# Rotated queries from three products a pair: the swapped rope product is replaced by DMA copies, and DMA places all query and key rows

**Trace summary.** The page is one execution under the profiler, slowest core; times in us unless marked ns, Lnnn a source line. Parts: engine busy times, 40 slices in busy tenths (PEclk is TensorE's granted clock), DMA queues, the critical chain, the costliest instruction groups (busy, mean ns, idle before and its releaser), DMA issues.

```text
span 475.1 us, 7577 instructions
## 1 busy us (share of the span) xinstructions
PE 426.1 (90%) x2810; PEld 222.1 (47%) x2810; DVE 307.1 (65%) x607; ACT 227.7 (48%) x352; POOL 197.4 (42%) x205
## 2 busy tenths in 40 slices
PE   0977797894989999999998999999999999999991
PEld 0533342331445434445344355555566666665561
DVE  5297549353698416885249899856577765576654
ACT  2555541543434565445655256645443455444440
POOL 3267573225451167241465523423134432244325
PEclk9998989997999999999999899999999999999998
DMA  9943050000110101000111111000000000000001
GB/s 213 207 102 81 12 128 23 1 22 1 29 39 4 43 22 24 22 23 2 46 23 36 32 44 46 24 1 0 1 2 0 1 1 1 1 11 12 22 1 45
DMA packets 27316, 16.09 MB, mean 34 GB/s; under 512 B 14096, under 2 KB 26128, under 8 KB 27280
## 3 DMA queue, kind: packets, MB, share of 16 engines
q1 hardware_dynamic: 22608, 14.29, 12.4%
q10 hardware_dynamic: 4672, 1.31, 1.5%
HBM read 8.26 MB, written 1.05 MB: 20 GB/s over the span
## 4 chain that ended last, share of the span: by engine, by line
PE 68%; DVE 20%; ACT 4%; issue 4%; POOL 2%; DMA 1%; POOLq 0%; SPq 0%; DVEq 0%; ACTq 0%
PE PS L862 16%; PE PS L864 15%; PE PS L866 15%; DVE MXB L1326 8%; PE PS L1038 6%; PE PS L972 4%; PE PS L1006 3%; ACT PT L753 2%; PE PS L943 2%; DVE RAW L1387 2%; DMA X<-in_L_attn_x_dram 1%; PE PS L1085 1%; DVE BITS L1391 1%; DVE STG L1318 1%; PE PS L891 1%
## 5 line engine op out<-in xcount | busy, mean ns | idle before, releaser
L753 ACT ACTIVATE PT<-PS,nrm 128x1024 f32<-128x1024 f32 (+3 forms) x96 | 86.3, 901 | 109.0 <-PE PS L1025 81.4
L1326 DVE TENSOR_REDUCE MXB<-PS 128x1 f32<-128x512 f32 (+3 forms) x152 | 91.4, 655 | 20.9 <-PE PS L978 11.5
L631 POOL TENSOR_TENSOR QQ<-PT,QQ 128x512 f16<-128x512 f32 x32 | 37.0, 1156 | 86.1 <-ACT QQ L853 86.1
L972 PE MATMUL PS<-KK,QQ 128*128 128x512 f16 (+3 forms) x192 | 53.1, 337 | 15.3 <-issue 6.2
L862 PE MATMUL PS<-QQ,KK 128*128 128x512 f16 (+3 forms) x192 | 63.7, 332 | 0.0
L864 PE MATMUL PS<-QQ,KK 128*128 128x512 f16 (+3 forms) x192 | 63.2, 329 | 0.0
L866 PE MATMUL PS<-QQ,KK 128*128 128x512 f16 (+3 forms) x192 | 63.0, 328 | 0.0
L544 POOL TENSOR_TENSOR QQ<-STG,QQ 128x512 f16<-128x512 f32 x32 | 36.3, 1157 | 33.5 <-ACT QQ L726 33.5
L839 ACT ACTIVATE PT<-PS,SM 128x512 f32<-128x512 f32 x32 | 22.0, 688 | 58.7 <-PE PS L866 58.7
L562 POOL TENSOR_TENSOR DQ<-RAW,SG 128x1024 f32<-128x1024 f16 x12 | 23.0, 1913 | 46.2 <-DVE RAW L1396 40.3
L1038 PE MATMUL PS<-PT,V 128*17 128x512 f32 (+3 forms) x384 | 41.7, 508 | 0.0
(11 more groups left out here) (192 smaller groups left out, 894.9 us busy)
## 6 DMA issues: line engine op xcount, KB each, us to landing
KK<-KST SPq DMA_DIRECT2D x32, 128.0 KB, 2.4
X<-in_L_attn_x_dram SPq DMA_DIRECT2D x2, 512.0 KB, 5.5
RAW<-L_ffn_gate_W_packed_dram SPq DMA_DIRECT2D x4, 256.0 KB, 3.6
KK<-KR SPq DMA_DIRECT2D x8, 128.0 KB, 2.4
KK<-KR SPq DMA_DIRECT2D x4, 256.0 KB, 4.2
RAW<-n_L_ffn_up_W_packed_dram SPq DMA_DIRECT2D x4, 256.0 KB, 2.9
RAW<-L_ffn_down_W_packed_dram SPq DMA_DIRECT2D x4, 256.0 KB, 2.7
out_dram<-X SPq DMA_DIRECT2D x8, 128.0 KB, 1.7
```

The lines of the kernel that those rows point to most:

```text
L631: nc.gpsimd.tensor_tensor(IH[:, k % 3, 1, :], itr[:, k % 2, :], IH[:, k % 3, 0, :], ALU.subtract).then_inc(m_lo, 1)
L753: nc.scalar.activation(PT[:, k % 2, 2 * p:2 * p + 2, 0:w], PS[:, 2 * p:2 * p + 2, 0:w], ACT.Exp, scale=ESC).then_inc(s_ex, 1)
L972: mm = nc.tensor.matmul(PS[:, b, w * i:w * i + w], QQ[:, n % 3, h0 + i, 0, 128 * s:128 * s + 128], KK[:, g % 2, h0 + i, 0, k0:k1], start=( ...
L1326: V_.tensor_reduce(MXB[:, n % 2, part, s, h0:h0 + nh], bank(aux_bank("unit", u), nh * (k1 - k0)).rearrange("p (h t) -> p h t", h=nh), AX.X ...
```

**Timings so far.**

| what | value |
|---|---|
| time, median of 3 runs | 475.82 us (475.25 to 477.11) |
| profiled execution: time, span of the core, granted clock | 476.89 us, 475.1 us, 0.978 |
| TensorE (PE) busy | 426.1 us, 90% |
| VectorE (DVE) busy | 307.1 us, 65% |
| ScalarE (ACT) busy | 227.7 us, 48% |
| GpSimd (POOL) busy | 197.4 us, 42% |
| chain that ended last, by engine | PE 68%, DVE 20%, ACT 4%, issue 4%, POOL 2%, DMA 1% |
| PE busy, 0 to 20 us / 20 to 40 / 40 to 60 / 60 to 80 | 8.9 / 14.9 / 16.0 / 17.0 us |
| PE busy, 110 to 400 us | 277.3 of 290 us |

**Computes.**

```python
# attention, x: [1, 1024, 256], 16 heads; the rope parts rotate even/odd pairs of columns
c_kv   = x @ W_dkv                                  # [1024, 128]
x_dq   = x @ W_dq                                   # [1024, 128]
k_rope = apply_rope(x @ W_kr, cos, sin)             # [1024, 64], shared by all heads
q_nope = einsum('bsk,hkc->bhsc', x_dq, W_qc)        # 64 columns a head
q_rope = apply_rope(einsum('bsk,hkr->bhsr', x_dq, W_qr), cos, sin)   # 64 columns a head
k_nope = einsum('bsk,hkc->bhsc', c_kv, W_uk)
v      = einsum('bsk,hkd->bhsd', c_kv, W_uv)        # 16 columns a head
score  = q_nope @ k_nope^T + q_rope @ k_rope^T      # causal
out    = softmax(score / sqrt(16)) @ v @ W_o
# apply_rope: r0 = x0*cos - x1*sin, r1 = x0*sin + x1*cos for each pair (x0, x1)
# MLP, width 2048, weights from a table of 16 values times a scale for 32 codes
inter  = gelu_tanh(x @ Wg^T) * (x @ Wu^T)
out    = inter @ Wd^T
x = x + layernorm(attn(layernorm(x))); x = x + layernorm(mlp(layernorm(x)))
```

**Change tried.** A pair of heads gets three jobs: K (keys), R (the rope columns of both heads, 128 columns) and N (the other columns of both heads). The rope product with swapped halves is no longer made from weights of its own: from pair 4 on VectorE multiplies R by the sine table into a staging tile, four DMAs exchange its blocks of 32 rows, and GpSimd subtracts it; for pairs 0 to 3 TensorE makes S from the same weights in four pieces of 32 columns each. R and N are split into QR and QN, and DMAs copy their rows to QQ, whose heads now all have rope rows on partitions 0 to 63. For the first pairs the high parts are copied ahead of the low ones. The key rope of both halves is made at once, one half on each half of the partitions. The opening and all lists of steps are ordered anew; the norms of the weights are taken in two steps, the tables are loaded in another order, and the first codes of the MLP are loaded at step 10.

```diff
-        WQ = WP[:, 0:4096].rearrange("p (s h c) -> p s h c", s=2, h=H)
-        WSW = WP[:, 4096:6144].rearrange("p (s q c) -> p s q c", s=2, q=PR)
-        WUK = WP[:, 6144:8192].rearrange("p (s q c) -> p s q c", s=2, q=PR)
+
+
+        WR = WP[:, 0:2048].rearrange("p (s q c) -> p s q c", s=2, q=PR)
+        WN = WP[:, 2048:4096].rearrange("p (s q c) -> p s q c", s=2, q=PR)
+        WUK = WP[:, 4096:6144].rearrange("p (s q c) -> p s q c", s=2, q=PR)
+        QR = WP[:, 6144:8192].rearrange("p (a s t) -> p a s t", a=2, s=2)
 
...
-        KINDS = "KABS"
...
+        KINDS = "KRN"
+        SWAPS = 4
+        LOAD_STEP = 10
...
+        EARLY = [("R", 2), ("S", 2), ("N", 2)]
+        FIRST_JOBS = [("K", 0), ("K", 1), ("R", 0), ("S", 0), ("R", 1), ("S", 1), ("N", 0), ("N", 1),
+                      ("K", 2), ("K", 3)] + EARLY
+        STEP_JOBS = [[] for t in range(4 * NQ)]
+        for j, t in enumerate(JOB_STEPS):
+            m, kind = j // 3, KINDS[j % 3]
+            if (kind, m) not in FIRST_JOBS:
+                STEP_JOBS[t].append((kind, m))
+                if kind == "R" and m < SWAPS:
+                    STEP_JOBS[t].append(("S", m))
+        JOB_ORDER = FIRST_JOBS + [j for jobs in STEP_JOBS for j in jobs]
+
...
-            def rope_rows(buf, i, cols):
-
-                for e in range(2):
-                    r = slice(64 * e, 64 * e + 64)
-                    for p in range(2):
-                        sp.dma_start(KK[r, buf, 2 * p + e, :, cols], KR[r, :, cols])\
-                            .then_inc(ld_kr[i], 16)
-
-            def place_keys(m):
+            def rope_rows(buf, hf, part, done):
+
+                for i in range(part.start, part.stop):
+                    sp.dma_start(KK[0:64, buf, :, i, 512 * hf:512 * hf + 512],
+                                 KR[64 * hf:64 * hf + 64, i, :].unsqueeze(1)
+                                 .broadcast_to([64, HG, 512])).then_inc(done, 16)
+
+            def key_rows(m, part, done):
 
                 n, p = divmod(m, 2)
                 g, hf = divmod(n, 2)
+                for e in range(2):
+                    sp.dma_start(KK[64:128, g % 2, 2 * p + e, part, 512 * hf:512 * hf + 512],
+                                 KST[64 * e:64 * e + 64, m % 3, part, :]).then_inc(done, 16)
+
+            def place_keys(m):
+
+                n, p = divmod(m, 2)
                 sp.wait_ge(s_klo, m + 1)
                 if m >= 2:
                     sp.wait_ge(ld_k[m % 2], 32 * (m // 2))
                 if n >= 3 and p == 0:
                     sp.wait_ge(s_sc, 2 * (LAST[n - 3] + 1))
+                key_rows(m, BOTH, ld_k[p])
+
+            def swap(m):
+
+                sp.wait_ge(s_rs, m + 1)
+                if m >= 2:
+                    sp.wait_ge(s_rot, m - 1)
+                if m >= SWAPS + 2:
+                    sp.wait_ge(ld_sw[m % 2], 64 * ((m - SWAPS) // 2))
+                for r in range(4):
+                    o = r ^ 1
+                    sp.dma_start(STG[32 * o:32 * o + 32, 4 + m % 2, :],
+                                 STG[32 * r:32 * r + 32, 2 + m % 2, :]).then_inc(ld_sw[m % 2], 16)
+
+            def query_rows(m, src, row, part, done):
+
+                n, p = divmod(m, 2)
                 for e in range(2):
-                    r = slice(64 - 64 * e, 128 - 64 * e)
-                    sp.dma_start(KK[r, g % 2, 2 * p + e, :, 512 * hf:512 * hf + 512],
-                                 KST[r, m % 3, :, :]).then_inc(ld_k[m % 2], 16)
-
-            load_codes(0)
-            load_codes(1)
-            sp.wait_ge(s_plo, 3)
-            rope_rows(0, 0, slice(0, 512))
-            place_keys(0)
-            place_keys(1)
+                    sp.dma_start(QQ[row:row + 64, n % 3, 2 * p + e, part, :],
+                                 src[64 * e:64 * e + 64, m % 2, part, :]).then_inc(done, 16)
+
+            def place_queries(m):
+
+                n, p = divmod(m, 2)
+                part = LO if m < SWAPS else BOTH
+                if m >= 2:
+                    sp.wait_ge(ld_q[p], 64 * n)
+                if n >= 3 and p == 0:
+                    sp.wait_ge(s_sc, 2 * (LAST[n - 3] + 1))
+                sp.wait_ge(s_nl, m + 1)
+                query_rows(m, QN, 64, part, ld_q[p])
+                sp.wait_ge(s_lo, m + 1)
+                query_rows(m, QR, 0, part, ld_q[p])
+
+            def place_high(m):
+
+                n, p = divmod(m, 2)
+                if m >= 2:
+                    sp.wait_ge(ld_qh[p], 64)
+                sp.wait_ge(s_nh, m + 1)
+                query_rows(m, QN, 64, HI, ld_qh[p])
+                sp.wait_ge(s_qhi, m + 1)
+                query_rows(m, QR, 0, HI, ld_qh[p])
+
+            BOTH, HI, LO = slice(0, 2), slice(0, 1), slice(1, 2)
+            for m in range(2):
+                sp.wait_ge(s_kh, m + 1)
+                key_rows(m, HI, ld_kh[m])
+            sp.wait_ge(s_rhi, 1)
+            rope_rows(0, 0, HI, ld_kr[0])
+            for m in range(2):
+                place_high(m)
+            for m in range(2):
+                sp.wait_ge(s_klo, m + 1)
+                key_rows(m, LO, ld_k[m])
+            sp.wait_ge(s_rlo, 1)
+            rope_rows(0, 0, LO, ld_kr[1])
+            rope_rows(0, 1, BOTH, ld_kr[2])
+            for m in range(2):
+                place_queries(m)
             place_keys(2)
             place_keys(3)
+            place_high(2)
...
             def rotate(m):
 
-                n, p = divmod(m, 2)
-                a, b, w = (STG[:, 3 * (m % 2) + k, :] for k in range(3))
-                if m >= 2:
-                    pool.wait_ge(s_rs, 3 * (m + 1))
-                    pool.wait_ge(s_klo, m + 1)
-                    if dequantized[0]:
-                        pool.wait_ge(s_deq, dequantized[0])
-                    nc.gpsimd.tensor_tensor(a[0:64, :], a[0:64, :], w[0:64, :], ALU.add)\
-                        .then_inc(s_rot, 1)
-                    pool.wait_ge(s_rot, 2 * m - 3)
-                    nc.gpsimd.tensor_tensor(b[64:128, :], b[64:128, :], w[64:128, :], ALU.add)\
-                        .then_inc(s_rot, 1)
-                if m == 0:
-                    pool.wait_ge(s_rot3, 2)
+                a = STG[:, m % 2, :]
+                pool.wait_ge(ld_sw[m % 2], 64 * ((m - SWAPS) // 2 + 1))
+                pool.wait_ge(s_rc, m + 1)
+                nc.gpsimd.tensor_tensor(a, a, STG[:, 4 + m % 2, :], ALU.subtract).then_inc(s_rot, 1)
+
+            def query_low(m):
+
                 pool.wait_ge(s_qhi, m + 1)
-                for e in range(2):
-                    i = nc.gpsimd.tensor_tensor(QQ[:, n % 3, 2 * p + e, 1, :], (a, b)[e],
-                                                QQ[:, n % 3, 2 * p + e, 0, :], ALU.subtract)
-                i.then_inc(s_lo, 1)
+                nc.gpsimd.tensor_tensor(QR[:, m % 2, 1, :], STG[:, m % 2, :], QR[:, m % 2, 0, :],
+                                        ALU.subtract).then_inc(s_lo, 1)
 
...
+            def key_rope(j):
+                for k in range(2):
+                    for hf in range(2):
+                        mm = nc.tensor.matmul(PS[64 * hf:64 * hf + 64, SETUP_BANKS[2 + j], :],
+                                              (KR2, KR2S)[j][:, k, :], xT[hf][:, k, :],
+                                              start=(k == 0), stop=(k == 1),
+                                              tile_position=(0, 64 * hf))
+                mm.then_inc(s_pj, 1)
+
...
             def aux_free(use):
 
                 st, m = aux_before(use)
-                if st == "job":
-                    pe.wait_ge(*((s_rs, turned(m)) if m % 4 else (s_kn, m // 4 + 1)))
+                done = {"weights": s_wfr, "shift": s_mte, "unit": s_mx, "values": s_vs, "K": s_kn, "N": s_nl,
+                        "R": s_rc if m < SWAPS else s_rs, "S": s_rs}[st]
+                pe.wait_ge(done, m + 1)
+
+            def qjob(kind, m):
+
+                n, p = divmod(m, 2)
+                g, hf = divmod(n, 2)
+                b = jobbank(kind, m)
+                if (kind, m) not in FIRST_BANKS:
+                    aux_free((kind, m))
+                if m == 4:
+                    pe.wait_ge(s_ulo, 2)
+                    pe.wait_ge(s_wlo, 5)
+                q, cols = 2 * g + p, slice(512 * hf, 512 * hf + 512)
+                x = [(CK if kind == "K" else XD)[:, s, cols] for s in range(2)]
+                w = [{"K": WUK, "N": WN, "R": WR, "S": WR}[kind][:, s, q, :] for s in range(2)]
+                if kind != "S":
+                    split_mm(bank(b), w, x).then_inc(s_aux, 1)
                 else:
-                    pe.wait_ge({"rope": s_rkf, "weights": s_wfr, "shift": s_mte, "unit": s_mx}[st],
-                               m + 1)
-
-            def rope(i):
-
-                aux_free(("rope", i))
-                for k in range(2):
-                    mm = nc.tensor.matmul(bank(aux_bank("rope", i)), (KR2S, KR2)[i][:, k, :],
-                                          xT[1][:, k, :],
```

(201 more changed lines are left out.)

543 lines of the change are left out of this document (271 added, 272 removed), and 14 rows, old and new, of the table UNIT_STEPS.

**Forecast.** TensorE was taken to bound the kernel nearly everywhere after the first 90 us, with waits counting only in the opening. The sum was 475.8 - 7.9 (products) - 3.6 (key rope) - 4 (opening) = 460.3 us; predicted 460, range 450 to 469.

**Effect.** The edit saved 5.0% of the run time.

The kernel after takes 452.25 us (median of 4 runs, 450.44 to 454.09), the kernel before on the same chip 475.53 us (4 runs). The ratio is 0.9504, 95% interval 0.9459 to 0.9549: 23.3 us less, where 15.5 were forecast. The profiled execution of the kernel after is the slowest of its four (454.09 us), so its trace holds some 2 us that the median does not.

What follows compares the result with a forecast made beforehand.

Steps and rivals of the forecast that it cites:

- the opening: Start of the stream: late-rope wait gone and reductions for group 1 earlier, less the DMA placements; net gain 4 us.
- GpSimd loses two additions per pair, but is off the path: Rotation of each pair of heads: GpSimd does two additions fewer, for which the sum counted no gain.
- The wait for the late rope goes: Opening: the second half's key rope with its VectorE work held the stream from 48.9 to about 58 us; this wait goes.
- The 3.6 us counted for the two dropped rope products: Key rope: both halves cost what one did, so two later TensorE products, 1.77 and 1.79 us, go.
- 12 jobs of three products at 0.22 us, 7.9 us: Pairs from 4 on: the fourth product goes, 12 jobs of three 512-column TensorE products, saving 7.9 us.
- The pieces run side by side: First four pairs: the swapped product's four 32-row pieces overlap on TensorE and should cost little.
- The placements: DMA copies of query rows: about 10 us of queue in the opening, much overlapped; later 6.6 us per pair, otherwise idle.
- The rival: Placements delay first scores by 10 us and seven later groups by 0.7 us each, no opening gain: 479.3 us; slower 0.05.

**Why the prediction was right, and where it was short.**

The forecast was 460 us with a range of 450 to 469, and faster with a chance of 0.92; measured were 452.25 us. The direction and the range held, the range with some luck: it was 19 us wide, and the measured time lies 2.25 us from its lower end. The middle was 8 us too high, and the sum behind it was made of two terms that were too large and one that was far too small: of the opening, for which it took 4 us, the time up to the end of group 0 alone is 12.3 us shorter (93.81 to 81.50 us).

**The main cause is that group 1 starts earlier.** The stream of scores can't pass from group 0 to group 1 before VectorE has reduced the maxima of group 1, and these need its queries. Before, the shift of group 1 was copied at 86.38 us, after at 74.57: 11.8 of the 23 us. Two chains ran ahead of those queries in parallel: the rope of the keys' second half, in TensorE and VectorE, and GpSimd's low parts and swapped copies of the weights of later pairs of heads. With the late rope alone left out of the kernel before it took 475.5 us against 475.4; with GpSimd's weight work left out as well, 468.4 against 476.1 us, and the shift came at 78.32 us. So removing both chains is worth 7.7 us, and the first of them alone nothing in the time. Alone it did bring the queries 2.3 us earlier, but TensorE then stood idle from 58.4 to 61.2 us and was granted only 1.2 GHz from 61.2 to 70.4, which cost 2.7 us behind the queries. What GpSimd's work alone is worth was not tried; in the trace before, VectorE has its part of those queries done at 59.6 us and GpSimd is free of the weights at 61.7, so it can be some 2 us (an estimate from these two). The kernel after removes both: it makes the rope in the opening, has no swapped weights and makes the low parts a piece at a time between the steps. No run takes the other 3.7 us (78.32 to 74.57) apart; its stream begins 2.9 us earlier, its first scores 1.1 us (46.95 against 48.06). The list with early maxima belongs to it: set back to the old steps, the kernel after took 457.7 us, 5.5 us more. In the kernel before, with both chains gone, the early list brought nothing (468.6 us); its trace has the queries of the second pair waiting 4.93 us for GpSimd. These prices overlap and can't be added.

**"GpSimd loses two additions per pair, but is off the path": wrong.** This is the step that failed. GpSimd was busy for 42% of the span, but in the stretch before group 1 the queries stood behind it. The share of the whole said nothing of that stretch; the row of 14 reductions at 77.18 us was seen in the chain, and what let it start only then was not asked. With GpSimd's work on the weights left out beside the late rope, the shift of group 1 came at 78.32 us in place of 86.85.

**The wait for the late rope goes: it did not bring a gain by itself.** The forecast gave the opening 4 us net, from this wait and earlier reductions less the placements. The wait was there, from 48.9 to 58 us, but GpSimd's work on the weights, a chain of nearly the same end, lay beside it. The 3.6 us counted for the two dropped rope products were worth nothing alone either: with the late rope left out of the kernel before (475.5 against 475.4 us) TensorE waited 2.8 us for the swapped weights and 2.3 us for the queries in their place, and then worked for 9.2 us at half the clock.

**12 jobs of three products at 0.22 us, 7.9 us: over-sized.** With 12 such jobs put back into the kernel after it took 457.2 us, so they are worth 5.0 us. In part the products fill a wait: in the stretch of group 3 three of them, 1.95 us of work, cost 0.85 us (43.17 against 42.32 us in the kernel after with only group 1's maxima moved), and a wait of 1.6 us for a maximum is gone with them. The rest of the 2.9 us is mixed with differences of the granted clock between the traces and stays open.

**The pieces run side by side: right.** That a swapped product in four pieces costs about what a whole one does came true: twelve quarter-width products take 0.76 us in the chain, three full ones 0.65 us (3 x 0.22). The rope of the keys for both halves is 3.7 us busy in one place, about what one half cost (1.77 and 1.79 us), and the two products in the stream are gone. The Trainium skill, TensorEngine Tiling (Array Packing), Key Properties, says that different tiles can execute their matmuls in parallel; this case's trace agrees, with those 0.76 us.

**The placements: a cost, but small.** The rival, that the copies delay the first scores by their full queue of 10 us, forecast 479 us. The queue was as long as said (each issue 0.62 us), but it ran beside the first maxima and the early jobs, and TensorE waited 1.8 us at its end. The swap by DMA has a price of its own: with the swapped product made by TensorE for all pairs the kernel took 456.4 us, 0.8 us less than with 12 ordinary products put back (457.2 us). As the products in pieces are 1.3 us longer for 12 jobs, the swap costs some 2 us in all, an estimate. It costs most in group 1, 44.69 us long without it and 48.25 with it, where the rotation on GpSimd stands behind a reduction over the partitions and holds the copy that the exponentials stand behind: TensorE waits 4.9 us. The kernel before waits 6.2 us behind the same reduction.

**What stays open.** Group 1 is 5.1 us shorter, of which two dropped jobs are 1.1 us; leaving out both chains of the opening changed nothing in it (53.25 against 53.33 us), so 4 us have no tested cause. Groups 4 and 5 together are 6.2 us shorter (68.93 against 62.74 us), and with the 12 jobs put back still 4.3 us. The trace before shows a wait of 1.6 us for a maximum in group 5 and a granted clock of 0.97 there, after it is 1.00 with 0.9 us of waits; that the new step lists do this was not tried.

**What to carry to other kernels.**

An engine that is busy for 42% of the span can still be the one that a stage waits for: look for the moment at which the next stage's first input appears, and write down every chain that ends near it before one of them is priced. Where two chains end within some 2 us of each other, removing one can bring no more than those 2 us; here a lower clock took even them, and removing both brought 7.7 us. When an experiment measures nothing, look in its trace whether something moved and was paid for elsewhere, by the granted clock above all. Work taken from the busiest engine is worth its full time only where that engine never waits; here it was 5.0 of 7.9 us. Before a stretch of two traces is compared, look at its granted clock in both, and at a second run with the same work.

**What the runs showed of the hardware.**

- The reduction over the partitions on GpSimd takes 0.38 us, but nothing starts on GpSimd for 5.74 us before it and for 7.01 us after it. In the kernel before the two gaps are 5.76 and 7.72 us, and in the kernel with the swapped products on TensorE 5.80 and 6.76 us. Some 13 us pass on that engine around it, in a stretch in which the rotations need it; the input of the reduction was written by 80.4 us, 8.2 us before it ran.
- An addition of 128x512 f32 from SBUF on VectorE took 1.46 us beside a GpSimd operation and 0.69 us alone:

```profile
26.65 1.46 DVE L1454 TENSOR_TENSOR STG<-STG 128x512 f32<-128x512 f32 x1
...
44.25 0.69 DVE L1454 TENSOR_TENSOR STG<-STG 128x512 f32<-128x512 f32 x1
```

  and GpSimd at that time:

```profile
25.18 2.38 POOL L594 TENSOR_TENSOR KST<-STG,KST 128x512 f16<-128x512 f32 x2 [4.97 <-ACT STG L798]
```

  At 44.25 us GpSimd had no work. The Trainium skill, SBUF — State Buffer, Who interferes with whom, says that a VectorE instruction with two SBUF inputs contends with a GpSimd instruction that reads SBUF; the trace agrees, with 1.46 against 0.69 us.
- GpSimd adds 64 rows of 512 in 1.26 us and 128 rows in 1.25 us: in this case halving the rows saved nothing, so one operation for a pair in place of two half ones takes half the time.
- A kernel with less work for TensorE was granted a lower clock. With the late rope of the keys left out, TensorE was idle from 58.4 to 61.2 us and its granted clock was 0.50 (1.2 GHz) from 61.2 to 70.4; with GpSimd's work on the weights left out as well, it was 1.00 (2.4 GHz) from 46 to 90 us. The lower clock made eight products over the values 1.91 us long and not 1.05.
- The clock also differs between executions over the same work. The stretch of group 3, 288 records each, took 44.29 us at a mean granted clock of 0.96 in one trace and 42.32 us at 1.00 in another.
